# b_2 added by VectorE on the way out of PSUM, and both experts' numbers loaded in front of the first layer

**Trace summary.** The page is one execution under the profiler, slowest core; times in us unless marked ns, Lnnn a source line. Parts: engine busy times, 40 slices in busy tenths (PEclk is TensorE's granted clock), DMA queues, the critical chain, the costliest instruction groups (busy, mean ns, idle before and its releaser), DMA issues.

```text
span 1465.6 us, 34845 instructions
## 1 busy us (share of the span) xinstructions
PE 1137.6 (78%) x11474; PEld 807.0 (55%) x11475; DVE 1018.4 (69%) x2172; ACT 694.4 (47%) x1514; POOL 560.8 (38%) x597
## 2 busy tenths in 40 slices
PE   6775888888797888888897409999927999967766
PEld 5742565665555656565575207777715666643333
DVE  6788878778788878878876341111136888857997
ACT  2331656565666656666687603333313333343332
POOL 7242837648275673827500060000062333303331
PEclk9976999899998989999999759999968999975675
DMA  4514120312203022220300780111030000000000
GB/s 139 198 43 97 36 62 7 72 32 48 57 12 80 13 48 57 48 55 5 88 2 12 220 293 30 32 32 34 24 105 1 0 0 0 1 0 8 14 18 18
DMA packets 72010, 75.05 MB, mean 51 GB/s; under 512 B 34916, under 2 KB 53479, under 8 KB 71751
## 3 DMA queue, kind: packets, MB, share of 16 engines
q1 hardware_dynamic: 69240, 66.16, 16.5%
q0 software_dynamic: 2640, 7.21, 1.4%
HBM read 37.89 MB, written 10.22 MB: 33 GB/s over the span
## 4 chain that ended last, share of the span: by engine, by line
issue 28%; PE 25%; DVE 23%; POOL 6%; DVEq 5%; ACT 5%; SPq 5%; DMA 3%; POOLq 0%; ACTq 0%
DVE row_max L1256 6%; DVE PT_lo L1271 4%; PE banks L1666 4%; PE banks L1747 3%; PE banks L1950 2%; PE banks L1728 2%; PE banks L1701 2%; PE banks L1729 2%; PE banks L1763 2%; POOL sorted_x L767 2%; DVE Lr L1575 2%; DVE AT_lo L1482 2%; ACT AT_hi L1076 1%; DVE m L1571 1%; DMA XN<-lo_k 1%
## 5 line engine op out<-in xcount | busy, mean ns | idle before, releaser
L1271 DVE TENSOR_TENSOR PT_lo<-P,PT_hi 128x1024 f16<-128x1024 f32 (+1 forms) x192 | 221.5, 1155 | 8.3 <-ACT PT_hi L942 4.7
L1256 DVE TENSOR_REDUCE row_max<-banks 128x4 f32<-128x512 f32 x288 | 187.5, 681 | 52.1 <-PE banks L1701 37.3
L934 ACT ACTIVATE P<-banks 128x512 f32<-128x512 f32 (+1 forms) x320 | 165.0, 561 | 77.3 <-PE banks L1731 40.1
L1701 PE MATMUL banks<-K,Q 128*128 128x256 f16 (+3 forms) x480 | 124.2, 316 | 73.8 <-DMA XN<-lo_k 40.9
L942 ACT ACTIVATE PT_hi<-P 128x1024 f16<-128x1024 f32 (+1 forms) x192 | 161.8, 843 | 1.5 <-PE banks L1747 0.9
L1728 PE MATMUL banks<-Q,K 128*128 128x512 f16 (+3 forms) x384 | 133.7, 348 | 3.2 <-DMA Qz<-shift 3.2
L1747 PE MATMUL banks<-V_hi,PT_hi 128*128 128x65 f16 x1152 | 132.7, 200 | 1.3 <-DVE PT_lo L1271 1.2
L1747 PE MATMUL banks<-V_lo,PT_hi 128*128 128x64 f16 x1152 | 132.4, 198 | 0.0
L1747 PE MATMUL banks<-V_hi,PT_lo 128*128 128x65 f16 x1152 | 131.8, 198 | 0.0
L1729 PE MATMUL banks<-Qz,XN 128*128 128x512 f16 (+3 forms) x384 | 130.8, 348 | 0.0
L1666 PE MATMUL banks<-xnT,w_qk 128*128 128x512 f16 x384 | 102.4, 410 | 25.1 <-DVE row_max L1256 11.7
(11 more groups left out here) (276 smaller groups left out, 3010.7 us busy)
## 6 DMA issues: line engine op xcount, KB each, us to landing
W<-in_L_ffn_W SPq DMA_DIRECT2D x16, 1024.0 KB, 12.0
x_in<-in_x SPq DMA_DIRECT2D x16, 512.0 KB, 4.1
K<-hi SPq DMA_DIRECT2D x64, 128.0 KB, 2.4
Q<-hi SPq DMA_DIRECT2D x32, 128.0 KB, 2.3
Q<-lo_q SPq DMA_DIRECT2D x32, 128.0 KB, 2.4
Qz<-hi SPq DMA_DIRECT2D x32, 128.0 KB, 2.3
XN<-lo_k SPq DMA_DIRECT2D x32, 128.0 KB, 2.4
sorted_x<-zeros POOLq DMA_DIRECT2D x23, 128.0 KB, 4.5
```

The source lines that it names most:

```text
L934: nc.scalar.activation(P[:, s % 3, a:e], bank(at)[:, 0:e - a], ACT.Exp).then_inc(probs_ready, 1)
L1256: nc.vector.tensor_reduce(row_max[:, h, 4 * u:4 * u + 4], bank(at).rearrange("p (c t) -> p c t", c=4), AX.X, ALU.max).then_inc(row_max_rea ...
L1271: nc.vector.tensor_tensor(PT_lo[:, s % 3, 0:w], P[:, s % 3, 0:w], PT_hi[:, s % 3, 0:w], ALU.subtract).then_inc(PT_lo_ready, 1)
L1701: last = nc.tensor.matmul(dst, Q2[:, par, h, b * T + q * 128:b * T + (q + 1) * 128], K2[:, par, h, b * T + ks[0] * 128:b * T + (ks[-1] + 1 ...
```

**Old kernel.**

| | before |
|---|---|
| time, median of 3 runs | 1471.81 us (1470.79 to 1474.5) |
| profiled execution | 1467.45 us, span 1465.6 us |
| granted TensorE clock, mean of the span | 0.883 |
| TensorE busy | 1137.6 us (78%) |
| VectorE busy | 1018.4 us (69%) |
| ScalarE busy | 694.4 us (47%) |
| stretch from the first to the last b_2 matmul, 893.7 to 1067.0 us | TensorE busy 161.02, VectorE 26.33, ScalarE 58.55 of 173.3 us, granted clock 1.00 |

**Computes.**

```python
logits = x @ Wr + br
idx = jnp.argmax(logits, axis=-1)
gates = ...                                  # softmax probability of the chosen expert
for ei in range(e):                          # e = 8, W1 [8, 256, 1024], W2 [8, 1024, 256]
    h = jax.nn.gelu(xf @ W1[ei] + b1[ei], approximate=False)
    y = h @ W2[ei] + b2[ei]
    mask = (idxf == ei).astype(xf.dtype)
    out = out + y * (gf * mask)[:, None]
```

**Modification.** b_2 is loaded onto all 128 partitions instead of one, by a transfer that reads the same 8 KB 128 times. VectorE reads the slot's expert and adds the row of b_2 while it takes y out of PSUM, where it copied before, and waits once for b_2 and W2. TensorE's matmul for b_2 is gone. TensorE reads the number of the second layer's expert in front of the first layer, right beside the one of the first layer's expert, and no longer between the transposes and the second layer.

```diff
-            b_2 = sb("b_2", [1, EXPERTS * D], stack=st)
+            b_2 = sb("b_2", [128, EXPERTS * D], stack=st)
...
-            sp.dma_start(b_2[:], ins["L0_ffn_b2"].rearrange("(a e) d -> a (e d)", a=1)).then_inc(w2_in, 16)
+            sp.dma_start(b_2[:], bass.AP(ins["L0_ffn_b2"].tensor, 0, [[0, 128], [1, EXPERTS * D]])).then_inc(w2_in, 16)
...
             def evac_y(s, u, i):
+                e = dve.value_load(expi[0:1, bass.ds(s, 1)], min_val=0, max_val=EXPERTS - 1)
                 dve.wait_ge(slot_product_done, s + 3)
                 if not isinstance(i, int) or i >= 1:
                     dve.wait_ge(ys_stored[u], 16 * i)
-                nc.vector.tensor_copy(ys[:, u, :], bank(6 + u)[:, 0:256]).then_inc(ys_ready, 1)
+                alone(dve)
+                nc.vector.tensor_tensor(ys[:, u, :], bank(6 + u)[:, 0:256], b_2[:, bass.ds(e * D, D)], ALU.add).then_inc(ys_ready, 1)
...
+            dve.wait_ge(w2_in, 160)
             evac_y(0, 0, 0)
...
+            def expert(s):
+                return pe.value_load(expi[0:1, bass.ds(s, 1)], min_val=0, max_val=EXPERTS - 1)
+
             def up(s, u):
-                e = pe.value_load(expi[0:1, bass.ds(s, 1)], min_val=0, max_val=EXPERTS - 1)
+                e = expert(s)
...
-            def down(s, u):
-                e = pe.value_load(expi[0:1, bass.ds(s, 1)], min_val=0, max_val=EXPERTS - 1)
+            def down(s, u, e):
                 pe.wait_ge(gelu_done, s + 3)
...
                 for f in range(8):
-                    nc.tensor.matmul(bank(6 + u)[:, 0:256], gelT[:, u, f, :], W2[:, bass.ds(e, 1), f, :].rearrange("p a f -> p (a f)"), start=(f == 0), stop=False)
-                nc.tensor.matmul(bank(6 + u)[:, 0:256], const("ones")[0:1, :], b_2[0:1, bass.ds(e * D, D)], start=False, stop=True).then_inc(slot_product_done, 1)
+                    last = nc.tensor.matmul(bank(6 + u)[:, 0:256], gelT[:, u, f, :], W2[:, bass.ds(e, 1), f, :].rearrange("p a f -> p (a f)"), start=(f == 0), stop=(f == 7))
+                last.then_inc(slot_product_done, 1)
...
             def slot(s, u, i):
 
+                e = expert(s)
                 up(s + 1, 1 - u)
                 if i is not None:
                     tr_xs(s + 2, u, i)
-                down(s, u)
+                down(s, u, e)
```

More of the change, by code:

```diff
@@ L1896, in _ @@
             pe.wait_ge(w2_in, 160)
-            down(0, 0)
+            down(0, 0, expert(0))
             slot(1, 1, 1)
@@ L1903, in _ @@
             slot(SLOT_TILES - 2, 1, None)
-            down(SLOT_TILES - 1, 0)
+            down(SLOT_TILES - 1, 0, expert(SLOT_TILES - 1))
             pe.wait_ge(ys_ready, SLOT_TILES)
```

**Estimate beforehand.** TensorE was taken to set the pace in the slots. Losing 0.62 us for b_2 plus 0.22 to 0.45 us for the load over 23 slots gave 19 to 25 us, taken as 20: 1452 us, 1445 to 1461 in 8 cases of 10.

**Outcome.** Change in run time: -1.7%.

| | before | after |
|---|---|---|
| time, median | 1471.57 us (1470.79 to 1474.5, 4 runs) | 1443.91 us (1443.64 to 1445.81, 4 runs) |
| ratio | 1 | 0.9829, 95% interval 0.9808 to 0.985 |
| profiled execution, span | 1467.45 us, 1465.6 us | 1443.81 us, 1442.0 us |
| first to last time that VectorE takes y out (22 slots) | 894.4 to 1067.4 = 173.0 us | 893.6 to 1043.5 = 149.9 us |
| rest of the span behind it | 398.2 us | 398.5 us |

The kernel is faster by 1.7% by the ratio; the quotient of the two medians is 0.981, inside the ratio's interval. The two traces differ by 23.6 us, and 23.1 us of that lie in the stretch between the first and the last y, 1.05 us in each of 22 slots.

The account below looks back on a forecast made before the run.

Parts of the forecast that it names:

- TensorE sets the pace of the slots, so what leaves it comes off the end: In the slots VectorE's copy idled 95.8 us for TensorE's b_2 matmul, ScalarE's gelu 52.1 us for the first layer.
- VectorE's add, its own load of the number and the broadcast cost nothing: Off the path: add 425 ns like the copy, its load runs while waiting, broadcast about 3 us before the W2 burst.
- The b_2 matmul is worth 0.62 us a slot, 14 us: On TensorE, 0.33 us of weight loads waiting for issue and 0.29 us of loading leave; 14 us if no load is hidden.
- the pause of 0.33 us between the weight loads ahead of the first layer: On TensorE, claimed to stay without the b_2 matmul, then standing behind the last matmul of the second layer.
- The load of the second layer's number costs 0.45 us, and half to all of it is hidden in front of the first layer: Gap ahead of second layer, 0.78 against 0.33 us without a number; moved behind slow fp32 matmuls, half to all hidden.
- The two terms add up: Per slot, 0.62 us for the b_2 matmul plus 0.22 to 0.45 us for the moved load, 19 to 25 us over 23 slots.
- the sum of 20 us: Total saving taken over the 23 slots, from an expected 19 to 25 us.
- the stated range of 1445 to 1461 us: Whole kernel's time in 8 cases in 10, around 1452 us; faster by over 0.3% 0.91.
- The way to a slower kernel: Both loads fully exposed before the first layer, slow broadcast pushing W2 some 10 us into first slots: 1482 us; slower 0.03.

Follow-up runs that it names:

- run 56: Not a label of a run: the words belong to "its fp16 matmuls run 56 ns apart", the spacing of the first layer's matmuls.

**Why the prediction was right in its direction and wrong in its terms.**

The work goes in 23 slots of 128 tokens, and each slot has a first layer in fp16, transposes and a second layer in fp32 on TensorE. The main cause of the measured outcome is that TensorE no longer does the b_2 matmul: with b_2 moved alone and the load of the number left between the transposes and the second layer, the stretch from the first to the last time that VectorE takes y out of PSUM fell from 173.0 to 153.1 us, 19.9 of the 23.1 us that the whole change saves there, and the kernel's time to 0.9872 of before (0.9844 to 0.9901).

- **TensorE sets the pace of the slots, so what leaves it comes off the end: right.** 23.1 of the 23.6 us between the two traces lie in the slots, and the rest of the span behind them kept its length, 398.2 against 398.5 us. But before, its matmuls and its sequencer set it by turns (the sequencer waited 22.1 us of the stretch, the matmuls 12.3 us), and after, the sequencer alone does: it waited 2.0 us.
- **VectorE's add, its own load of the number and the broadcast cost nothing: right.** The add takes 424 ns (the copy 425 ns) and VectorE still waits 70.9 us for TensorE; the broadcast passes in about 3 us in the pause ahead of W2.
- **The b_2 matmul is worth 0.62 us a slot, 14 us: mis-sized.** It measured 0.90 us, 19.9 us over 22 slots. The time from the start of a second layer to the next first layer fell by 0.73 us (4.28 to 3.55): the 0.63 us from b_2's start to the first layer, which the forecast had, and 0.10 us of the second layer's time ahead of it, which it had not. The forecast also let the pause of 0.33 us between the weight loads ahead of the first layer stay; with b_2 gone it is 0.03 us. Another 0.09 us came from the first layer and 0.10 us from the gap ahead of the second. What moved these 0.19 us is open. Working out the address of b_2's row isn't ruled out: with that row at a fixed address the stretch stayed at 173.0 us, but there the matmul still stood, and the sequencer only waited longer (24.3 us instead of 22.1 us).
- **The load of the second layer's number costs 0.45 us, and half to all of it is hidden in front of the first layer, 0.22 to 0.45 us a slot saved: this step failed.** With the b_2 matmul gone, one more load cost 0.60 us a slot in front of the first layer and 0.65 us behind it. Moving the load on top of b_2's move saved only 0.15 us a slot, 3.2 us (153.1 to 149.9). The pause ahead of the second layer did go (0.88 to 0.29 us), but the first layer grew from 2.69 to 3.15 us. The slow fp32 matmuls give TensorE's sequencer a lead, and the forecast took that lead for free cover. It isn't: the first layer uses it up, because its fp16 matmuls run 56 ns apart and the sequencer, with their address work, feeds one in 78 ns (a triple in 0.235 us). The lead at the start of a first layer was 1.57 us with b_2 moved alone and 0.87 us with the load moved too. Two runs show what follows. A third load at the same place left a lead of 0.30 us and cost 0.60 us a slot, 13.3 us; and with the first layer at a fixed address, both loads kept, the layer fell to 2.67 us and the stretch to 136.9 us.
- **The two terms add up: wrong.** The load moved alone, with the b_2 matmul kept, saved 13.8 us, b_2 alone 19.9 us, together 23.1 us. Both draw on the same 22.1 us for which the sequencer waited before: the load alone left 8.1 us of them, b_2 alone 4.6 us, both 2.0 us. With the b_2 matmul in place the sequencer had room to hide the load (first layer 2.83 us); taking the matmul out then saved 0.72 us a slot behind the second layer and gave 0.32 us back in the first layer.

The errors went in opposite ways, 6 us too little for b_2 and 2 to 7 us too much for the load, and so the sum of 20 us came near the 23.1 us of the slots; that is luck and not the mechanism. The median, 1443.91 us, still lies 1.1 us below the stated range of 1445 to 1461 us: the medians moved by 27.7 us, and some 4 us of that are not in the two traces. The way to a slower kernel that the forecast named, two loads fully exposed and W2 pushed back, didn't occur: the loads cost lead, but the broadcast of b_2 was over about 12 us before W2 began.

**What to carry to other kernels.**

An instruction that is moved behind slow matmuls is hidden only if the sequencer's lead there isn't needed by what follows: price the sequencer's work over the whole loop, the loads of numbers and the address work of the fast stream included, and look for how long it waits: here 22.1 us of waiting was about all that there was to gain without taking work from the sequencer. A small matmul that is taken out of a saturated TensorE is worth, as here, the time from its start to the next stream's, plus what its absence does to its neighbours; measure it alone. And when TensorE shows no idle time, compare the starts of its matmuls with their best spacing before calling it bound by matmuls.

**What the runs showed of the hardware.**

TensorE was busy for 149.5 of 149.9 us and yet short of instructions: its records overlap (a matmul's record lasts 220 ns, the spacing is 56 ns), and at a spacing of 78 ns no idle time appears. Removing the address work alone took 13.0 us off that "full" stretch.

Reading a number into a register shows as a record of about 0.30 us on TensorE's sequencer, but holds it for about 0.65 us until the next can start, and one more cost 0.65 us a slot behind the first layer and 0.60 us in front of it. The Trainium skill, "Perfetto Trace Analysis", Sequencer Loop, says that a sequencer reads one instruction after another, pushes those of the engine into a queue and carries out control instructions itself; the runs agree, since a load ahead of the first layer slows the layer's tail (triples 0.235 us apart) and a third one slows all of it.

A fed stream of weight load and 128-column fp16 matmul ran at 55.6 ns a pair here (2.67 us for 48). The Trainium skill, "TensorE: Matmul & The Clock Gate", Back-to-back issue gap, gives about 81 ns for such a sustained stream. The trace differs: that is near the 78 ns of the stream that waits for its sequencer, and the measured 55.6 ns decide for one that doesn't.
